# Last stage of a decoder layer: transposes of the probabilities one step later, and the feed-forward laid anew on the four steps of a tile

## The diff under test

Pb gets eight buffers (one for each unit of a tile) in place of four, and an exponential waits for the transposes of the unit eight back. PE transposes a step's probabilities one step later, so units 6 and 7 of a tile come in the next period; there tile p - 1 is `b`. The loops over the four steps are written out, with another order on every engine: products 2 and 3 of the first matrix move from the last step of period p + 1 to the first step of period p + 2, and the transposes of hq and the rest of the feed-forward move with them. The operations themselves stay the same.

```diff
--- before.py
+++ after.py
@@ -1437,7 +1437,7 @@
             st2, mv2, ve2, rstd2 = tb("st2", [P, 6]), tb("mv2", [P, 2]), tb("ve2", [P, 1]), tb("rstd2", [P, 1])
             qn = tb("qn", [P, HID])
             nmax, esum, rsum = (tb(n, [P, UN]) for n in ("nmax", "esum", "rsum"))
-            Pb = tb("Pb", [P, 4, 512])
+            Pb = tb("Pb", [P, UN, 512])
             PT = tb("PT", [P, 2, HC, 512])
             xn = tb("xn", [P, HID])
             am1, amc1, rec1, qs1, inv1 = (tb(n, [P, 1]) for n in ("am1", "amc1", "rec1", "qs1", "inv1"))
@@ -1514,7 +1514,7 @@
                     at(pe, "Pn", t, UN, u + 1)
                     at(pe, "PT", t, UN, u)
                     for k in range(HC):
-                        last = pe.transpose(pT[:, k * P:(k + 1) * P], Pb[:, u % 4, k * P:(k + 1) * P], ident)
+                        last = pe.transpose(pT[:, k * P:(k + 1) * P], Pb[:, u, k * P:(k + 1) * P], ident)
                     last.then_inc(sem("T_full"), 1)
 
                 def ctx_by_key(t):
@@ -1571,34 +1571,51 @@
 
                 def period(p):
                     cur, nxt, b, c, d = tile(p, 0), tile(p, -1), tile(p, 1), tile(p, 2), tile(p, 3)
-                    for j in range(HC):
-                        t, v = (cur, j + 1) if j + 1 < HC else (nxt, 0)
-                        if t is not None:
-                            scores(t, v)
-                        if j == 0 and b is not None:
-                            values(b)
-                        if j == 1 and d is not None:
-                            product2(d, 1)
-                        if j == 3 and b is not None:
-                            product1(b, 0)
-                            product1(b, 1)
-                        if cur is not None:
-                            probabilities(cur, 2 * j)
-                        if j == 0 and d is not None:
-                            product2(d, 0)
-                        if j == 2 and cur is not None:
-                            ctx_by_key(cur)
-                        if j == 3 and c is not None:
-                            hq_by_channel(c, 0)
-                        if j == 3 and b is not None:
-                            product1(b, 2)
-                            product1(b, 3)
-                        if cur is not None:
-                            probabilities(cur, 2 * j + 1)
-                        if j == 2 and b is not None:
-                            xq_by_channel(b)
-                        if j == 3 and c is not None:
-                            hq_by_channel(c, 1)
+
+                    if cur is not None:
+                        scores(cur, 1)
+                    if d is not None:
+                        hq_by_channel(d, 0)
+                    if b is not None:
+                        probabilities(b, 6)
+                    if c is not None:
+                        product1(c, 2)
+                    if d is not None:
+                        hq_by_channel(d, 1)
+                    if b is not None:
+                        probabilities(b, 7)
+                    if c is not None:
+                        product1(c, 3)
+                    if d is not None:
+                        product2(d, 0)
+
+                    if cur is not None:
+                        scores(cur, 2)
+                    if b is not None:
+                        values(b)
+                    if cur is not None:
+                        probabilities(cur, 0)
+                    if d is not None:
+                        product2(d, 1)
+                    if cur is not None:
+                        probabilities(cur, 1)
+
+                        scores(cur, 3)
+                        ctx_by_key(cur)
+                        probabilities(cur, 2)
+                        probabilities(cur, 3)
+
+                    if nxt is not None:
+                        scores(nxt, 0)
+                    if cur is not None:
+                        probabilities(cur, 4)
+                    if b is not None:
+                        xq_by_channel(b)
+                    if cur is not None:
+                        probabilities(cur, 5)
+                    if b is not None:
+                        product1(b, 0)
+                        product1(b, 1)
 
                 scores(0, 0)
                 all_periods(pe, period)
@@ -1607,8 +1624,8 @@
             def _(act):
                 def exps(t, u):
                     at(act, "nmax", t, UN, u + 1)
-                    at(act, "T_full", t, UN, u - 3)
-                    act.activation(Pb[:, u % 4, :], pS[u % 2][:, :], ACT.Exp, bias=nmax[:, u:u + 1],
+                    at(act, "T_full", t, UN, u + 1 - UN)
+                    act.activation(Pb[:, u, :], pS[u % 2][:, :], ACT.Exp, bias=nmax[:, u:u + 1],
                                    accum_out=esum[:, u:u + 1]).then_inc(sem("P"), 1)
 
                 def probabilities(t, u):
@@ -1655,40 +1672,59 @@
 
                 def period(p):
                     cur, nxt, b, c, d = tile(p, 0), tile(p, -1), tile(p, 1), tile(p, 2), tile(p, 3)
-                    for j in range(HC):
-                        if j == 0 and d is not None:
-                            hq_by_channel(d, 1)
-                        t, v = (cur, j + 1) if j + 1 < HC else (nxt, 0)
-                        if t is not None:
-                            exps(t, 2 * v)
-                            exps(t, 2 * v + 1)
-                        if j == 0 and c is not None:
-                            squares(c, 3)
-                            tanhs(c, 0)
-                        if j == 1 and c is not None:
-                            tanhs(c, 2)
-                        if j == 3 and b is not None:
-                            squares(b, 0)
-                        if cur is not None:
-                            probabilities(cur, 2 * j)
-                        if j == 0 and c is not None:
-                            tanhs(c, 1)
-                        if j == 1 and c is not None:
-                            tanhs(c, 3)
-                        if j == 2 and cur is not None:
-                            ctx_by_key(cur)
-                        if j == 3 and c is not None:
-                            hq_by_channel(c, 0)
-                        if j == 3 and b is not None:
-                            squares(b, 1)
-                        if cur is not None:
-                            probabilities(cur, 2 * j + 1)
-                        if j == 2 and b is not None:
-                            xq_by_channel(b)
-                        if j == 2 and nxt is not None:
-                            context(nxt)
-                        if j == 3 and b is not None:
-                            squares(b, 2)
+
+                    if cur is not None:
+                        exps(cur, 2)
+                        exps(cur, 3)
+                    if d is not None:
+                        hq_by_channel(d, 0)
+                    if b is not None:
+                        probabilities(b, 6)
+                    if c is not None:
+                        squares(c, 0)
+                    if d is not None:
+                        hq_by_channel(d, 1)
+                    if b is not None:
+                        probabilities(b, 7)
+                    if c is not None:
+                        squares(c, 1)
+                        squares(c, 2)
+                        tanhs(c, 0)
+
+                    if cur is not None:
+                        exps(cur, 4)
+                        exps(cur, 5)
+                    if c is not None:
+                        squares(c, 3)
+                        tanhs(c, 1)
+                    if cur is not None:
+                        probabilities(cur, 0)
+                    if c is not None:
+                        tanhs(c, 2)
+                    if cur is not None:
+                        probabilities(cur, 1)
+
+                        exps(cur, 6)
+                        exps(cur, 7)
+                        ctx_by_key(cur)
+                    if nxt is not None:
+                        context(nxt)
+                    if cur is not None:
+                        probabilities(cur, 2)
+                    if c is not None:
+                        tanhs(c, 3)
+                    if cur is not None:
+                        probabilities(cur, 3)
+
+                    if nxt is not None:
+                        exps(nxt, 0)
+                        exps(nxt, 1)
+                    if cur is not None:
+                        probabilities(cur, 4)
+                    if b is not None:
+                        xq_by_channel(b)
+                    if cur is not None:
+                        probabilities(cur, 5)
 
                 act.wait_ge(sem("ctx_in"), 16 * B)
                 context(0)
@@ -1705,7 +1741,7 @@
                 def normalise(t, u):
 
                     at(pool, "rsum", t, UN, u + 1)
```

(120 more changed lines are left out.)

## The program it belongs to

```python
x = x + delta_net(layernorm(x), ...)                       # first stages
x = x + cross_attention(layernorm(x), ctx_2048, ctx_2048)  # softmax(q k / sqrt(64)), 8 heads
x = x + ffn(layernorm(x), w1, w2)

def ffn(x, w1, w2):            # w1 (2048, 512), w2 (512, 2048)
    h = bitlinear(x, w1)
    h = new_gelu(h)            # 0.5 h (1 + tanh(c (h + 0.044715 h^3)))
    return bitlinear(h, w2)

def bitlinear(x, w):           # activations rounded to 8 bits by row, weights to -1, 0, 1 by row
    x_q = activation_quant(x)
    w_q, scale = weight_quant(w)
    return einsum('bsd,hd->bsh', x_q, w_q) * scale
```

## Where the time went without the edit

| | us |
|---|---|
| median of 3 runs | 3822.82 |
| lowest and highest | 3817.57 and 3829.63 |
| the profiled execution: its own time, and its span | 3821.51, 3819.7 |
| PE busy over the span | 3460.9 (91%) |
| DVE busy over the span | 2218.9 (58%) |
| stretch 3500 to 3600 us of the last stage | PE about 79, DVE about 86, ACT about 60, POOL about 35 of 100 us |

### Its profile

One profiled execution on the slowest core, in us unless ns is written; L12 is line 12 of the kernel. 1 busy time (PEld: TensorE's weight loads), 2 busy tenths in 40 slices (PEclk: granted clock), 3 DMA queues, 4 the chain that ended last, 5 costly groups with the idle time before them and its releaser, 6 DMA issues. The chain is left out here.

```text
span 3819.7 us, 63379 instructions
## 1 busy us (share of the span) xinstructions
PE 3460.9 (91%) x19798; PEld 2047.0 (54%) x19798; DVE 2218.9 (58%) x3884; ACT 1746.1 (46%) x4467; POOL 1726.2 (45%) x3100
## 2 busy tenths in 40 slices
PE   5899999999999999999999999999999994477776
PEld 4455555555555555555555555555555562233333
DVE  3555555555555555555555555555555554588887
ACT  2444444444444444444444444444444442355554
POOL 0455455545554555454555444555555540133332
PEclk9999999999999999999999999999999996588888
DMA  3111111111111111111111111111111104100000
GB/s 137 59 45 46 45 46 45 46 56 68 45 46 45 46 45 46 56 68 45 46 45 46 45 46 56 68 45 46 45 46 45 45 12 151 36 6 8 8 8 14
DMA packets 62311, 181.66 MB, mean 48 GB/s; under 512 B 7952, under 2 KB 8080, under 8 KB 51216
## 3 DMA queue, kind: packets, MB, share of 16 engines
q1 hardware_dynamic: 61968, 177.39, 12.6%
HBM read 164.79 MB, written 12.58 MB: 46 GB/s over the span
## 5 line engine op out<-in xcount | busy, mean ns | idle before, releaser
L468 PE MATMUL A<-xt,wqkv_sb 128*128 128x512 f32 x2048 | 985.1, 624 | 12.7 <-DMA cw<-in_convw 8.9
L961 DVE SCALAR_TENSOR_TENSOR cv<-A,cw,cv 128x511 f32<-128x511 f32 (+2 forms) x768 | 573.9, 747 | 468.0 <-ACT cv L745 449.8
L468 PEld LDWEIGHTS A<-xt,wqkv_sb 128*128 128x128 f32 x2048 | 400.9, 201 | 440.6 <-issue 433.3
L1174 POOL TENSOR_TENSOR gle<-con,cur 128x512 f32<-128x512 f32 x128 | 136.2, 1085 | 1046.1 <-PE A L479 1046.1
L533 PE MATMUL A<-wout_sb,yT 128*128 128x512 f32 x1024 | 477.3, 610 | 25.1 <-ACT yT L813 25.1
L509 PE MATMUL A<-wz_sb,xt 128*128 128x512 f32 x1024 | 458.0, 595 | 12.7 <-DVE cv L961 7.8
L1201 POOL TENSOR_TENSOR Xs<-Xs,Xd 128x126 f32<-128x126 f32 (+22 forms) x992 | 381.5, 385 | 77.7
L1198 POOL TENSOR_TENSOR Xd<-As,Xs 128x126 f32<-128x126 f32 (+22 forms) x992 | 369.3, 372 | 79.1 <-DVE As L995 8.4
L759 ACT ACTIVATE th<-cv 128x512 f32<-128x512 f32 x256 | 161.3, 630 | 439.2 <-DVE cv L961 439.2
L745 ACT ACTIVATE cv<-A,cw 128x512 f32<-128x512 f32 x256 | 175.4, 685 | 355.7 <-PE A L468 341.1
L509 PEld LDWEIGHTS A<-wz_sb,xt 128*128 128x128 f32 x1024 | 191.5, 191 | 248.0 <-issue 248.0
(11 more groups left out here) (190 smaller groups left out, 6390.6 us busy)
## 6 DMA issues: line engine op xcount, KB each, us to landing
wqkv_sb<-in_wqkv SPq DMA_DIRECT2D x64, 1024.0 KB, 6.4
wz_sb<-in_wz SPq DMA_DIRECT2D x32, 1024.0 KB, 7.2
wout_sb<-in_wout SPq DMA_DIRECT2D x32, 1024.0 KB, 5.8
wn<-in_w SPq DMA_DIRECT2D x8, 1024.0 KB, 5.2
a_x<-in_x SPq DMA_DIRECT2D x4, 1024.0 KB, 5.2
xT_scratch<-xts SPq DMA_DIRECT2D x4, 1024.0 KB, 3.9
xt<-xT_scratch SPq DMA_DIRECT2D x4, 1024.0 KB, 4.8
b_xacc<-in_x SPq DMA_DIRECT2D x4, 1024.0 KB, 5.6
```

Source lines behind the costliest of these rows:

```text
L468: last = pe.matmul(slot(kind, m)[:, :], wqkv_sb[:, k, n * P:(n + 1) * P], xt[:, k, :], start=(k == 0), stop=(k == HC - 1))
L961: ins = dve.scalar_tensor_tensor(o, slot(kind, m)[:, 0:T - j], cw[:, par, n, TAPS - 1 - j:TAPS - j], o, ALU.mult, ALU.add)
L1174: pool.tensor_tensor(gle[:, c % 2, :, :], le, per_head(cur[:, par, GLOG, c, :]), ALU.mult)\
```

## A guess before measuring

VectorE nearly bounds the last stage: new waits of 6.6 us replace 3.0, 3.6 us more a tile; thirteen full periods make 47 us, filling and draining even, less a little. Forecast 3867 us, range 3836 to 3892.

## On the chip

Change in run time: +1.6%.

| | before | after |
|---|---|---|
| median, us | 3822.26 (4 runs) | 3883.89 (4 runs) |
| ratio to before, 95% interval | | 1.0161, 1.0139 to 1.0184 |
| span of the profiled execution, us | 3819.7 | 3884.1 |
| a tile in full flow, us (mean of 12 intervals between starts of fed, which writes f) | 30.73 | 35.47 |

What follows compares the result with a forecast made beforehand.

Steps and rivals of the forecast that it cites:

- VectorE bounds the stage, so new waits of VectorE are the price: Last stage: VectorE nearly the bound; new waits of 6.6 us replace 3.0, so 3.6 us more a tile, about 34.4 us.
- The wait at hidden(c, 3): First step: VectorE idles 4.0 us after maximum(cur, 3) for product1(c, 3), behind exponential, two copies, transposes and products.
- The step that was mis-sized: In the chain to hidden(c, 3): PE's four transposes take 0.60 us and four products about half of 1.89.
- The wait at cube(c, 3): Second step: after maximum(cur, 5), squares(c, 3) stands behind exponentials; 0.88 us plus about 0.6 make 1.5 us.
- The wait ahead of hidden(c, 2): VectorE finds PE still at scores, hq's transposes and transposes 6: about 1.1 us, by estimate.
- VectorE's own work stays the same: Last stage: VectorE's own work and starts, about 27.8 us a tile, are unchanged by the change.
- Filling and draining are even, less a little: Outside the last stage's full periods: filling and draining taken as even, less a little; no size given.
- thirteen full periods: Last stage: thirteen periods have all four tiles; at 3.6 us more a tile they cost 47 us.
- Treating the waits as a plain sum: VectorE's new waits of 4.0, 1.5 and about 1.1 us added to 6.6 us a tile, in place of 3.0.
- The way to the other side that was named: At hidden(c, 3) 4.0 us shrink under 0.5; tile 0.2 us or more shorter, near 3805 us; faster had chance 0.10.

Runs made afterwards that it cites:

- the attention half of the change alone: Kernel before with eight buffers, transposes one step later and values(b), its statistics, quantise_x(b), xq's transposes moved accordingly; feed-forward as before: 3822.24 us, ratio 1.0008.

## Looking back

### Why the prediction was right, and where its terms were off

**The main cause.** The change puts ScalarE's copies from PSUM and its squares behind exponentials, and the exponentials wait for VectorE's maxima (in a stretch of 100 us ScalarE stood 41.4 us waiting for them, 27.1 before the change). VectorE then comes from these maxima straight to work that hangs, through PE or directly, on a copy or a square ScalarE has not started. With ScalarE's order alone written anew, so that in three of a tile's four steps the copies stand ahead of the exponentials and three of the four squares ahead of exponentials that they had stood behind, and all else as changed, the kernel took 3803.6 us in place of 3883.9: more than the whole loss of 61.6 us. With the late transposes, what hangs on them and the eight buffers alone, and the rest of the feed-forward as before, it took 3822.2 us, the time of before (ratio 1.0008): that half of the change is neither cost nor gain.

**VectorE bounds the stage, so new waits of VectorE are the price: right.** A tile went from 30.7 to 35.5 us. VectorE's greatest waits in full flow (us in total, times, longest), from 3400 to 3770 us before and from 3400 to 3820 us after:

```profile
DVE nmax L1753 <- PE pS L1509: 21.7, 36, 1.1
DVE h L1799 <- PE pH L1547: 16.1, 25, 1.0
DVE xacc L1762 <- PE pOx L1532: 2.7, 12, 0.2
...
DVE h L1835 <- PE pH L1547: 92.9, 33, 5.6
DVE hh L1841 <- ACT hh L1655: 18.1, 12, 1.5
```

Over exactly the 12 intervals all waits together are 40.5 us before, 3.4 a tile, and 113.1 after, 9.4 a tile: 6.0 more, where 3.6 were forecast. The tile grew by only 4.7, as VectorE's own work fell (see below).

**The wait at hidden(c, 3), where VectorE takes the last part of the first product, forecast 4.0 us: right in its chain, too small.** It is 5.2 to 5.6 us. The chain was as forecast: exponential, copy of hq, copy of probabilities 6, transposes, products. But PE idles 3.9 us in it for the copy, and then runs at a reduced rate: 1.03, 1.06 and up to 1.90 us for what took 0.62, 0.60 and 1.03 us just before the wait. With PE kept busy by products that nothing reads, those three were 0.62, 0.63 and 1.03 us again, and the wait 4.04 us. The step that was mis-sized took PE's durations from a stretch in which PE had been busy. The granted clock was 0.51 of full speed over the slow three and 1.00 over the same three ahead of the wait: the level of 1.2 in place of 2.4 GHz. (The Trainium skill's page "TensorE: Matmul & The Clock Gate", section "What's actually happening", names these two levels and says that the lower one is the default and that activity gives the higher one; the granted clocks here agree.)

**The wait at cube(c, 3) for a square that stands behind two exponentials, forecast 1.5 us: right.** It is 1.51 us in nearly every tile.

**The wait ahead of hidden(c, 2), where VectorE takes the third part, forecast 1.1 us: too small.** It is 1.4 us in tiles of 34.3 us, and 0.9 + 2.1 us at hidden(b, 1) and hidden(c, 2) in tiles of 36.3; the mean of all is 2.4. The prediction did not look at the fourth step. There, and in the third, PE idles 1.9 to 4.2 us for copies of probabilities that stand behind exponentials as well, and products 0 and 1 take up to 3.2 us, where with ScalarE's whole order written anew PE idles 2.0 us at most ahead of them and they take 1.9. With ScalarE's third and fourth steps alone put right, these waits fell to 0.7 us and the kernel took 3869.3 us.

**VectorE's own work stays the same: wrong, in the kernel's favour.** A tile less its waits is 27.4 us before and 26.05 after. Counted from start to start with the waits taken out, in one tile of each kernel, the four cubes take 2.4 us in place of 2.9, the four instructions hidden 2.7 in place of 3.1, qn 1.0 in place of 1.2 and the eight inverses 0.6 in place of 0.8: that is all of the 1.3 us. Before, three cubes in a row, the first begun while GpSimd was normalising, took 2.29 us, where two took 1.28 after; what shortened the others stays open. By this the forecast was lucky: without the 1.3 us, thirteen tiles with the waits as measured would have taken some 17 us more, about 3901 us by this estimate, above the stated range of 3836 to 3892 us (3867 forecast, 3883.9 measured).

**Filling and draining are even, less a little: wrong for filling.** Within the stage the first result came 11.8 us later (8.9 us between the profiles, as the stage began 3.0 us earlier in that of the changed kernel); the part behind the thirteenth result was 1.3 us shorter. Part of the 11.8 belongs to the first full period, which the prediction counted: 5.5 and 1.4 us at hidden(c, 3) and cube(c, 3). But the same two waits, 4.4 and 1.4 us, are there already one period earlier, when only tile d is missing, and that the prediction left out. At 4.7 us a tile, thirteen full periods make 62 us, where 47 were forecast.

**Treating the waits as a plain sum: right for the forecast, misleading for a repair.** With the two copies of the first step moved ahead the wait of 5.5 us vanished, but only 23 us came back (3861.3 us): cubes waited for squares, and products 0 and 1 ran slowly in nearly every tile. With the last square moved ahead, its 1.5 us vanished and nothing came back (3888.2 us). The waits are links of a loop between VectorE, ScalarE and PE, and the next link took over. The moves together, with the earlier squares and the second copies of the first step moved as well, gave 80 us, where the first-step copies, the last square and the late steps gave 23, 0 and 15 by themselves.

**The way to the other side that was named** (VectorE so late, or PE and ScalarE so far ahead, that the 4.0 us shrink to under 0.5, about 3805 us) did not happen in the changed kernel, as VectorE had nothing to do between the maxima and hidden(c, 3). The kernel with ScalarE's order written anew comes to nearly that time, 3803.6 us, but by another sum: its tile is 2.0 us shorter than before (28.7 us) and not 0.2, as all of VectorE's waits fell to 1.8 us a tile. That the two times agree is chance.

### What to carry to other kernels

When work is laid anew over in-order engines, walk through each engine's list and ask at every instruction that must wait for another engine what stands behind it that is ready already. Here copies that free PE stood behind exponentials, and a bound engine ended up waiting on them. Judge such a repair by moving all of the order at once, since one wait removed can turn up whole at the next link; and where PE will have idled, reckon its next instructions at the lower rate too (here 1.4 us on a wait of 4.0).

### What the runs showed of the hardware

PE's rate after a wait hung on small shifts. In the changed kernel the same program has tiles of 34.3 and of 36.3 us side by side: the trace has seven of the eight matmuls of products 0 and 1 in each, and they take 1.67 us (granted clock 1.00) in the first and 3.19 (0.50) in the second, after idle times of 4.2 and 1.9 us in the one and 3.3 and 2.4 us in the other. In the kernel with the copies of the first step moved ahead the eight took 3.62 us in nearly every tile. What sets which one comes was not settled. The lower rate cost little where VectorE did not wait on it: in the kernel with the attention half of the change alone, the eight matmuls of products 0 and 1 took 3.59 us and those of products 2 and 3 1.90 in most tiles, and those tiles took 30.4 us; in the two tiles in which it was the other way round (1.90, then 3.3 us) VectorE waited 1.3 us for them and the tile took 31.7.

VectorE and GpSimd slowed each other. With the last square moved ahead, two gelu parts (two SBUF inputs each) took 2.12 us beside GpSimd's normalising, against 1.29 us apart from it, and the two normalisations 2.48 us against 2.04, while the two maxima, which read PSUM, stayed at 1.28. The order of their starts seems to matter: in the changed kernel a gelu part that began 0.10 us ahead of such a pair took 0.67 us, no longer than apart from it, and the pair 2.47 (qn overlapped it too). (The Trainium skill's page "SBUF — State Buffer", section "Who interferes with whom", says that a VectorE instruction with two SBUF inputs contends with a GpSimd instruction that reads SBUF, as its second input comes through the shared read interface; the numbers agree.) So the wait of 1.5 us removed on VectorE moved its work into a slower place: its own work rose by 1.0 us a tile, its waits for the first product by 0.8, and nothing came back.
